# A self-attention order rewritten, value folds moved, and filler matmuls added

## The edit

Loads and arithmetic stay as they are. TensorE's order in self-attention is new: both `diagonal` sums come early and share a bank, `values(1)` comes behind the first four turned pairs, and the last two pairs are turned together. All of `fold_values` moves behind the last `project_self`. Fillers: 32 to 42 at the start, 6 to 4 behind the first turns, 10 at one place to 12 ahead of each of the first two turned groups, and 12 to 20 behind the folds. VectorE makes `ctx_hi` earlier and handles the last four heads in one step. `fold_queries` alternates the two row halves, two parts at a time, so that parts 4 and 5 both come in head 0 (part 5 was in head 1).

```diff
--- before.py
+++ after.py
@@ -186,7 +186,7 @@
...
-            bank = (ps_s[:, 0, :], ps_s[:, 1, :], ps_s[:, 3, :], ps_t[first % 2][:, :])[first // 2]
+            bank = (ps_s[:, 0, :], ps_s[:, 1, :], ps_s[:, 3, :], ps_t[0][:, :])[first // 2]
             col = first % 2 * P
...
@@ -202,10 +202,10 @@
         def chunk_width(c):
...
-        WARM, LEAD_WARM, VALUE_WARM, TURN_WARM = 32, 6, 10, 12
-        DIAG = ps_s[:, 0, 0:H], ps_s[:, 2, 2 * P:2 * P + H]
+        WARM, LEAD_WARM, GROUP_WARM, TURN_WARM = 42, 4, 12, 20
+        DIAG = ps_t[1][:, 0:H]
         Y_SELF = ps_s[:, 2, 0:P]
-        WQ_TURN = ps_t[1][:, 0:P]
+        WQ_TURN = ps_s[:, 3, 3 * P:4 * P]
         FIRST_ORDER = (2, 0, 1, 3)
...
         TG = -(-KT // 4)
@@ -324,8 +324,8 @@
             own_products(0)
...
             context_rest(0)
+            own_products(1)
             context_rest(1)
-            own_products(1)
             context_rest(2)
...
             inverse_root(1)
@@ -437,7 +437,7 @@
                 pe.wait_ge(ones_done, 1)
...
                 for p in range(k * NP // 2, (k + 1) * NP // 2):
-                    mm = pe.matmul(DIAG[k][:, 2 * p:2 * p + 2], qk_prod[:, p, :], head_ones[:, :], start=True, stop=True)
+                    mm = pe.matmul(DIAG[:, 2 * p:2 * p + 2], qk_prod[:, p, :], head_ones[:, :], start=True, stop=True)
                 mm.then_inc(diag_mm, 1)
...
             def values(n):
@@ -469,17 +469,13 @@
             pe.wait_ge(ks_done, 4)
...
             logits(2)
-            values(0)
+            diagonal(0)
             pe.wait_ge(es_done, 4)
...
             logits(3)
-            pe.wait_ge(wq_got, 16)
-            pe.transpose(WQ_TURN, w_wq[:, 0:P], ident[:, :]).then_inc(wqt_mm, 1)
-            pe.wait_ge(es_done, 8)
-            diagonal(0)
-            pe.wait_ge(wqt_cp, 1)
-            values(1)
-            stay_warm(VALUE_WARM, ps_s[:, 1, :])
+            values(0)
+            pe.wait_ge(gap_done, 1)
+            diagonal(1)
...
                 return pe.transpose(turned(c), o_self[:, c * P:(c + 1) * P], ident[:, :])
@@ -487,21 +483,23 @@
             def project_self(c):
...
+            pe.wait_ge(es_done, 8)
             for g in range(2):
+                stay_warm(GROUP_WARM, ps_s[:, 1, :])
                 pe.wait_ge(os_done, g + 1)
...
                 turn_self(2 * g + 1).then_inc(ot_mm, 1)
+            pe.wait_ge(gap_done, 2)
+            values(1)
             pe.wait_ge(es_done, 12)
-            diagonal(1)
-            pe.wait_ge(wv_got, 16)
-            pe.wait_ge(wo_got, 16)
+            pe.wait_ge(wq_got, 16)
+            pe.transpose(WQ_TURN, w_wq[:, 0:P], ident[:, :]).then_inc(wqt_mm, 1)
+            pe.matmul(Y_SELF, ident[:, :], x_in[:, 0, :], start=True, stop=False)
+            pe.wait_ge(po_got, 16)
             pe.wait_ge(ot_cp, 2)
-            fold_values(0, 4)
-            pe.wait_ge(po_got, 16)
-            pe.wait_ge(gap_done, 2)
-            pe.matmul(Y_SELF, ident[:, :], x_in[:, 0, :], start=True, stop=False)
             for c in range(4):
                 project_self(c)
+            pe.wait_ge(wqt_cp, 1)
             pe.wait_ge(os_done, 3)
...
             turn_self(5).then_inc(ot_mm, 1)
@@ -518,13 +516,15 @@
                 rows = slice(a * DK, (a + 1) * DK)
...
             pe.matmul(ps_y[:, P:P + 2], w_wk[:, 0, :], bq_heads[:, :], start=True, stop=True).then_inc(wqk_mm, 1)
-            for c in range(NP - 2, NP):
-                pe.wait_ge(os_done, c - 2)
-                turn_self(c).then_inc(ot_mm, 1)
-            for c in range(NP - 2, NP):
-                pe.wait_ge(ot_cp, c - 2)
-                mm = project_self(c)
-            mm.then_inc(ys_mm, 1)
+            pe.wait_ge(os_done, GROUPS)
+            turn_self(NP - 2)
+            turn_self(NP - 1).then_inc(ot_mm, 1)
+            pe.wait_ge(ot_cp, GROUPS)
+            project_self(NP - 2)
+            project_self(NP - 1).then_inc(ys_mm, 1)
+            pe.wait_ge(wv_got, 16)
+            pe.wait_ge(wo_got, 16)
+            fold_values(0, 4)
             pe.wait_ge(wqk_cp, 1)
...
             stay_warm(TURN_WARM, ps_t[1])
@@ -538,12 +538,14 @@
...
-                a, p0, n = QF_PARTS[part]
-                rows = slice(a * DK, (a + 1) * DK)
+                _a, p0, n = QF_PARTS[part]
                 for j in range(n):
-                    mm = pe.matmul(qf_bank(part)[:, j * P:(j + 1) * P], w_wk[rows, p0 + j, :], q_c[rows, p0 + j, :],
-                                   start=True, stop=True)
-                mm.then_inc(qf_mm, 1)
+                    for a in range(2):
+                        rows = slice(a * DK, (a + 1) * DK)
+                        mm = pe.matmul(qf_bank(part + a)[:, j * P:(j + 1) * P], w_wk[rows, p0 + j, :],
+                                       q_c[rows, p0 + j, :], start=True, stop=True)
+                        if j == n - 1:
+                            mm.then_inc(qf_mm, 1)
...
@@ -633,7 +635,6 @@
             bk_share(0, 4, ps_t[0][:, :])
...
             fold_queries(2)
-            fold_queries(3)
             pe.wait_ge(qflo_done, 2)
...
@@ -664,9 +665,6 @@
                         pe.wait_ge(qflo_done, 5)
...
                     turn(u, 2)
-                    if u == 1:
-                        pe.wait_ge(vo_cp, 4)
-                        fold_queries(5)
                     if u == 3:
...
                         value_bias(ps_y[:, 0:P])
@@ -759,7 +757,8 @@
             for g in range(GROUPS - 1):
...
                     exp_self(g, i)
-            exp_diagonal(0)
+                    if (g, i) == (2, 2):
+                        exp_diagonal(0)
             for i in range(2):
...
             exp_diagonal(1)
@@ -841,11 +840,10 @@
                 round_turned(u, 1)
...
                     round_queries(4)
+                    round_queries(5)
                 round_turned(u, 2)
...
                     exps(u + 1, 0)
-                if u == 1:
-                    round_queries(5)
             round_turned(H - 1, 3)
...
@@ -916,7 +914,7 @@
                 dve.wait_ge(diag_mm, k + 1)
...
                 dve.tensor_tensor(gap[:, heads].rearrange("p (g a j) -> p g a j", a=2, j=2),
-                                  DIAG[k][:, heads].rearrange("p (g j a) -> p g a j", a=2, j=2),
+                                  DIAG[:, heads].rearrange("p (g j a) -> p g a j", a=2, j=2),
                                   nmx[:, heads].rearrange("p (g a j) -> p g a j", a=2, j=2),
...
@@ -947,34 +945,31 @@
             keep_k(1)
...
             keep_k(2)
+            dve.wait_ge(ctx_got, 16)
+            dve.wait_ge(pad_done, 1)
+            dve.tensor_copy(ctx_hi[:, :], ctx_raw[:, :]).then_inc(ctxhi_done, 1)
             maxima_self(1, 0)
...
             maxima_self(2, 1)
-            dve.wait_ge(ctx_got, 16)
-            dve.wait_ge(pad_done, 1)
-            dve.tensor_copy(ctx_hi[:, :], ctx_raw[:, :]).then_inc(ctxhi_done, 1)
-            maxima_self(GROUPS - 1, 0)
-            maxima_self(GROUPS - 1, 1)
-            dve.wait_ge(wqt_mm, 1)
-            dve.tensor_copy(wq_turned[:, :], WQ_TURN).then_inc(wqt_cp, 1)
             diagonal_gap(0)
+            maxima_self(3, 0)
+            maxima_self(3, 1)
             weights(slice(0, 8))
...
             weigh_values(slice(4, 8))
+            diagonal_gap(1)
             copy_turned(1, 0, 2)
             copy_turned(2, 2, 4)
-            diagonal_gap(1)
+            dve.wait_ge(wqt_mm, 1)
+            dve.tensor_copy(wq_turned[:, :], WQ_TURN).then_inc(wqt_cp, 1)
             weights(slice(8, 12))
...
             copy_turned(3, 4, 6)
-            weights(slice(12, 14))
-            weigh_values(slice(12, 14))
-            weights(slice(14, H))
-            weigh_values(slice(14, H))
-            copy_turned(4, NP - 2, NP - 1)
-            copy_turned(5, NP - 1, NP)
+            weights(slice(12, H))
+            weigh_values(slice(12, H))
+            copy_turned(4, 6, NP)
             dve.wait_ge(ys_mm, 1)
...
             dve.tensor_copy(x1[:, :], Y_SELF).then_inc(x1_done, 1)
@@ -1093,7 +1088,7 @@
                     query_rest(4)
...
                     copy_share(1, 4, NP, ps_z)
-                if u == 2:
+                if u == 0:
                     query_rest(5)
```

## What the kernel has to compute

```python
# x (4, 256, 128), ctx (4, 1601, 128); 16 heads of 64
def self_attention(x):                       # x is layer-normed
    Q, K, V = (einsum('bmd,hdk->bhmk', x, P) for P in (P_q, P_k, P_v))
    w = softmax(where(causal, Q @ K.T * 8, -inf))
    o = einsum('bhmm,bhmv->bhmv', w, V)      # the diagonal alone
    return einsum('bhmv,hdv->bmd', o, P_o)

def cross_attention(x, ctx):                 # x is layer-normed
    q, k, v = x @ Wq + bq, ctx @ Wk + bk, ctx @ Wv + bv
    out = softmax(q @ k.T / 8) @ v @ Wo + bo + x
    return layernorm(out) * gamma + beta

x = x + self_attention(layernorm(x))
x = x + cross_attention(layernorm(x), ctx)
x = x + (silu(n @ Wg.T) * (n @ Wu.T)) @ Wd.T     # n = layernorm(x)
```

## Baseline

| | before |
|---|---|
| median of the timed runs | 177.45 us |
| the profiled execution's own time | 163.42 us |
| span of its slowest core, core 3 | 161.9 us |
| span and mean granted clock of cores 0, 5 and 7 | 158.2, 157.9 and 157.8 us, 1.000 |
| TensorE matmul busy, slowest core | 148.1 us, 91% |
| VectorE busy | 107.0 us, 66% |
| ScalarE busy | 91.8 us, 57% |
| granted clock of core 3, 10 to 15 us | 0.50 |
| granted clock of cores 2 and 6, 35 to 40 us | 0.68 and 0.66 |

### Profiler output for the unedited kernel

The page is one execution under the profiler, slowest core; times in us unless marked ns, Lnnn a source line. Parts: engine busy times, 40 slices in busy tenths (PEclk is TensorE's granted clock), DMA queues, the critical chain, the costliest instruction groups (busy, mean ns, idle before and its releaser), DMA issues.

```text
span 161.9 us, 3659 instructions; the slowest of 8 cores (157.8 to 161.9 us)
## 1 busy us (share of the span) xinstructions
PE 148.1 (91%) x1071; PEld 128.8 (80%) x1071; DVE 107.0 (66%) x288; ACT 91.8 (57%) x261; POOL 24.1 (15%) x39
## 2 busy tenths in 40 slices
PE   6479977988899699999999999999999999999873
PEld 6366634766888489899999999999999999999443
DVE  0401658454578797898788788787788787845532
ACT  3011545327556957867668668668758758755001
POOL 4111304801988200000000000000000000000110
PEclk9955999999999999999999999999999999999999
DMA  5789996400000000000000000000000000000000
GB/s 51 234 256 303 286 274 164 143 2 4 0 0 0 4 0 2 0 0 4 2 0 4 2 0 4 0 0 0 4 4 0 0 4 0 4 0 2 0 0 16
DMA packets 6848, 7.18 MB, mean 44 GB/s; under 512 B 749, under 2 KB 5934, under 8 KB 6830
## 3 DMA queue, kind: packets, MB, share of 16 engines
q1 hardware_dynamic: 6830, 6.96, 15.4%
HBM read 6.89 MB, written 0.07 MB: 43 GB/s over the span
## 4 chain that ended last, share of the span: by engine, by line
PE 81%; DMA 5%; DVE 5%; issue 4%; ACT 1%; POOL 1%; SPq 1%; DVEq 0%; POOLq 0%; ACTq 0%
PE ps_zy L587 20%; PE ps_t L577 14%; PE ps_s L564 8%; PE ps_s L565 7%; PE ps_s L568 7%; DMA w_pk<-in_pk 5%; PE ps_s L587 3%; PE ps_s L416 2%; PE ps_zy L613 2%; PE ps_zy L426 2%; PE ps_s L488 1%; PE ps_zy L544 1%; PE ps_s L426 1%; PE ps_t L447 1%; PE ps_t L408 1%
## 5 line engine op out<-in xcount | busy, mean ns | idle before, releaser
L821 ACT ACTIVATE pt_hi<-ps_t 128x512 fp32r<-128x512 f32 x64 | 33.1, 517 | 26.0 <-PE ps_t L577 25.2
L1017 DVE TENSOR_REDUCE mx<-ps_s 128x1 f32<-128x288 f32 (+1 forms) x64 | 35.5, 572 | 13.1 <-PE ps_s L568 13.1
L1045 DVE TENSOR_TENSOR pt_lo<-ps_t,pt_hi 128x512 fp32r<-128x512 f32 x64 | 36.1, 581 | 3.4 <-ACT pt_hi L821 3.3
L810 ACT ACTIVATE probs<-ps_s,ebias 128x512 f32<-128x512 f32 (+1 forms) x64 | 37.7, 594 | 0.1
L577 PE MATMUL ps_t<-ident,probs 128*128 128x128 f32 (+1 forms) x208 | 33.3, 273 | 0.7 <-DVE pt_lo L1045 0.7
L577 PEld LDWEIGHTS ps_t<-ident,probs 128*128 128x128 f32 (+1 forms) x208 | 24.8, 140 | 3.8 <-issue 1.3
L564 PE MATMUL ps_s<-ctx_hi,qf_hi 128*128 128x288 f32 (+1 forms) x64 | 25.9, 405 | 0.7 <-ACT probs L810 0.7
L587 PE MATMUL ps_zy<-pt_hi,keys_hi 128*128 128x256 f32 (+1 forms) x91 | 26.2, 288 | 0.0
L587 PE MATMUL ps_zy<-pt_lo,keys_hi 128*128 128x256 f32 (+1 forms) x91 | 26.0, 286 | 0.0
L587 PE MATMUL ps_zy<-pt_hi,keys_lo 128*128 128x256 f32 (+1 forms) x91 | 25.4, 279 | 0.0
L565 PE MATMUL ps_s<-ctx_lo,qf_hi 128*128 128x288 f32 (+1 forms) x64 | 22.1, 345 | 0.0
(11 more groups left out here) (175 smaller groups left out, 203.2 us busy)
## 6 DMA issues: line engine op xcount, KB each, us to landing
ctx_raw<-in_ctx_t SPq DMA_DIRECT2D x1, 800.5 KB, 10.8
keys_raw<-in_ctx_k SPq DMA_DIRECT2D x1, 768.0 KB
w_pq<-in_pq SPq DMA_DIRECT2D x1, 512.0 KB, 6.3
w_pk<-in_pk SPq DMA_DIRECT2D x1, 512.0 KB, 8.0
w_pv<-in_pv SPq DMA_DIRECT2D x1, 512.0 KB, 9.0
w_wq<-in_wq SPq DMA_DIRECT2D x1, 512.0 KB, 11.4
w_po<-in_po SPq DMA_DIRECT2D x1, 512.0 KB, 12.4
w_wv<-in_wv_t SPq DMA_DIRECT2D x1, 512.0 KB, 13.3
```

The costliest lines, as they stand in the source:

```text
L810: act.activation(probs[:, u % 2, CUTS[c]:CUTS[c + 1]], ps_s[:, c, 0:w], ACT.Exp, bias=ebias[:, u:u + 1], scale=TEMP, accum_out=sums[:, u, ...
L821: act.activation(hi, src, ACT.Copy).then_inc(pthi_done, 1)
L1017: return dve.tensor_reduce(mx[:, u, c:c + 1], ps_s[:, c, 0:chunk_width(c)], AX.X, ALU.max)
L1045: dve.tensor_tensor(lo, src, hi.bitcast(F32), ALU.subtract).then_inc(ptlo_done, 1)
```

## Expected

It took a chain of TensorE, VectorE and ScalarE waiting for each other until about 42 us as the bound. Terms -1.0, -0.3, -0.6, +1.1, -0.4, +0.8 gave -0.4 us, fillers 0.5 more: 176.5 us, range 174.6 to 178.3.

## Measured

Change in run time: +1.2%.

| | before | changed |
|---|---|---|
| median of all timed runs | 177.09 us (34) | 168.08 us (35) |
| time ratio to before, undisturbed runs | 1 | 1.012 (1.0071 to 1.0168) |
| profiled execution, own time | 163.42 us | 169.16 us |
| slowest core's span, profiled execution | 161.9 us | 167.6 us |
| cores whose clock fell between 50 and 66 us | 0 of 8 | 7 of 8 |

The change made the kernel slower by 1.2%, about 2.0 us of 164. The medians say the opposite only because, in both kernels, many runs have at least one die (four of the cores) at a lower clock and take over 175 us (25 of 34 runs before, 15 of 35 after); the ratio leaves those out, and with them runs over 1.5% above the fastest of their kernel, such as the profiled one of the changed kernel.

What follows compares the result with a forecast made beforehand.

Steps and rivals of the forecast that it cites:

- The schedule terms: Self-attention folds -0.3, single weighing -0.6, later turn of xn +1.1, alternated query folds -0.4, part 5 in head 0 +0.8 us.
- The two clock terms: Fillers before the first turn, -1.0 us on the slowest core, and fillers near 38 us on cores 2 and 6, -0.5 us.
- Fillers fit in the first gap and keep the slowest core at full clock: Before the first turn: ten more fillers fit TensorE's 1.32 us idle gap; 1.0 us gained, between 0 and 3.
- Fillers near 38 us keep cores at full clock: Near 38 us: fillers keep cores 2 and 6 at full clock, about 0.5 us gained.
- Half of the folds leaves the chain ahead of the projection: Self-attention: 1.16 us of TensorE folds leave the chain but mostly filled a VectorE wait; 0.3 us gained.
- One weighing of the last four heads and not two: Self-attention: a second weighing began 0.80 us behind the first; doing it once gains 0.6 us.
- Folds and fillers delay the turn of xn: Behind the projection: 3.5 us of folds and fillers make the turn wait about 1.1 us for TensorE.
- Alternated rows save 0.4 us: Query folds: alternating row halves makes twelve of them about 0.4 us shorter.
- Part 5 in head 0 costs 0.8 us: First head: ScalarE rounds a second tile, 0.60 us, ahead of the exponentials TensorE awaits; 0.8 us lost.

Runs made afterwards that it cites:

- both kernels with the late cast: Changed kernel with the ctx_hi cast put back late: ratio 1.0153 to the kernel before; the same with part 5 also back in head 1: 1.0129.

## Afterwards

### Why the prediction was wrong

The forecast was 176.5 us, faster by 0.9 us, with 0.88 on a change within 2%. The kernel is slower by 1.2% (ratio 1.012, 1.0071 to 1.0168), about 2.0 us. It stayed within 2%, but went the other way; and the medians, 177.09 us before and 168.08 us after, do not measure the change.

The main cause of the slowdown is TensorE's clock, and most of it in the first heads of cross attention: between 50 and 66 us it fell to 1.2 GHz on seven of eight cores, where it had fallen on none, and each fall costs about 1.7 us of full clock. Of 21 falls in the profiled execution of the changed kernel (7 before), 10 lie in this stretch. The mean granted clock went from 0.991 to 0.982, by estimate 1.5 us of 162. Two parts of the change go with the falls in this stretch. One is part 5 of the query folds, joined to part 4 in head 0: ScalarE rounds two tiles ahead of the exponentials that TensorE awaits, and head 1 loses work that had filled a wait. The other is the value folds moved behind the projection, with 20 fillers and not 12. With both, 14 of 16 profiled cores fell in this stretch; with the folds behind alone 9 of 24, with part 5 joined alone 1 of 8, with neither 1 of 16.

With part 5 alone put back the ratio went from 1.012 to 1.0058 (1.0013 to 1.0103), and one core of eight fell; 0.42 us of that 1.0 us is schedule, and the two intervals overlap. With half of the value folds also ahead of the projection again and 12 fillers behind it, the ratio was 1.0024 (0.9987 to 1.0061), with no more schedule gained and the mean clock back at 0.992. This interval lies wholly below that of the changed kernel (1.0071 to 1.0168), so the two parts together are the cause of most of the loss; folds and fillers were not parted. In the kernel before, part 5 joined alone gave 1.0041 (1.0004 to 1.0078), and folds behind with 20 fillers 1.0018 (0.9971 to 1.0065).

The schedule terms were +0.6 us in sum (-0.3, -0.6, +1.1, -0.4, +0.8); measured, by cores at full clock, +0.73 us. The two clock terms were -1.5 us; measured, 2.0 less 0.73, about +1.3 us. So the step that failed is the clock: the sum had it as a gain from fillers alone, and no term for clock that the change itself loses. The schedule's sum came out partly by luck, through errors that cancelled:

- *Fillers fit in the first gap and keep the slowest core at full clock, 1.0 us gained.* Right at the gap: the wait of 1.32 us became 0.15 us on the same core, and of the profiled cores 4 of 40 fell before 16 us with 42 fillers, 10 of 24 with 32. Wrong for the whole: the mean clock went from 0.991 to 0.982, because the clock fell elsewhere, near 20 us on two cores and between 50 and 66 us on seven.
- *Fillers near 38 us keep cores at full clock, 0.5 us.* Four cores of eight fell between 32 and 40 us, two before. No gain.
- *Half of the folds leaves the chain ahead of the projection, 0.3 us gained.* 0.49 us, measured with this move alone.
- *One weighing of the last four heads and not two, 0.6 us gained.* It lost 0.24 us. TensorE reaches the last turns 1.28 us behind the start of the projection of pairs 4 and 5 in both kernels (core 5 of each), since its own work on the key weights fills that time; the second weighing was hardly awaited. From these turns to the last projection 1.10 us pass, before 0.86: with one copy for both pairs, no copy overlaps a turn. The rest of the new order gives 0.15 us, so that the last projection ends 0.40 us earlier (17.48 against 17.88), 0.49 of it from the folds.
- *The early cast of the context was not in the sum.* Where the context is not there in time (core 0), VectorE waited 1.83 us and TensorE 3.10 us, and the clock fell. It is not the main cause: with the cast late the ratio was 1.0153 (1.0057 to 1.0249), with 0.57 us more schedule, as a product of VectorE then took 1.03 us and not 0.17 beside GpSimd's split of the context.
- *Folds and fillers delay the turn of xn by 1.1 us.* Right in kind; 0.73 us.
- *Alternated rows save 0.4 us.* They save 0.32 us of TensorE in the first twelve folds, which then waits 0.31 us for ScalarE. No row was behind the 0.4.
- *Part 5 in head 0 costs 0.8 us.* 0.58 us alone, 0.42 us in the changed kernel; its price in clock, together with the folds, was not in the forecast.

The time itself missed its range because it was set off from the median of 177.45 us, and not from the profiled execution's 163.42; the 14 us between them were seen and not followed.

How the clock falls fits in part what the page "TensorE: Matmul & The Clock Gate" of the Trainium skill says in Part 1: the gate has two levels and follows how busy TensorE has lately been. The trace agrees on the levels: windows of 2 us inside the fallen stretches show 0.50. That it fell more often because TensorE was 1.5 us less busy from 50 to 66 us does not come out of the runs: with part 5 joined alone TensorE was busy 13.5 us of the 16 on most cores and seven of eight kept full clock, and with the folds moved alone it was busy 14.6, as before, and four of eight lost it, with the other four just as busy. By the same section the gate's timing is free-running and does not begin with the kernel, which may be why nearly equal cores of one execution differ (core 2 kept its clock, 13.11 us busy, core 3 lost it, 13.15 us). No run here moves that phase.

What stays open is why folds and fillers behind the projection near 35 us go with a fallen clock 20 us later: 23 of 40 cores, against 2 of 24 with the folds ahead. These are single profiles, and whether it is the folds, the fillers, the shift of all later work, or the waits of heads 0 and 1, was not tried. The kernels with both parts also have the new order of self-attention; the kernel before with these two parts and nothing else was not run.

### What to carry to other kernels

A change of TensorE's order can cost more through its clock than through its schedule: here 0.73 us of schedule came with about 1.3 us of clock, and a forecast needs both. Parts that cost little clock alone can cost it together (1 of 8 and 9 of 24 cores fell, but 14 of 16 with both), so try them together as well as apart, and do not read the clock off the busy time of the stretch. Real work that sits in a wait (a fold in head 1) is free there; moved into a busier head it cost 0.42 to 0.58 us. Fillers and folds in front of a dependent step should be no longer than its wait: here they overran it by 0.73 us. Where the timed runs lie far above the profiled execution, forecast a ratio and not a time.

### What the runs showed of the hardware

- The clock fell on cores that did the same work as others that kept it: with part 5 joined and the folds behind on 14 of 16 cores, with only the folds behind on 9 of 24. The busy time from 50 to 66 us did not tell which: the clock fell at 13.15 of 16 us (changed kernel) and at 14.58 us (only the folds behind, four cores of eight), and was kept at 13.49 us (only part 5 joined, seven of eight).
- Sixty-four-row fp32 matmuls that alternate between the two row halves take 0.94 us for twelve records, on one half at a time 1.26 us; sixteen take 1.16 us alternating and 1.71 us one half after the other (only part 5 joined).
- While GpSimd split the context beside it, a VectorE operation on 128x8 values took 1.03 us in place of 0.17 us (`w_diag`, both kernels with the late cast).
